# Letting two weight loads run ahead in the GpSimd requantizing loop of an adaLN transformer layer

### What does this kernel compute?

```python
mod = (_silu(c) @ wmod).reshape(8, 6, 1, -1)
sa, ca, ga, sb, cb, gb = (mod[:, i] for i in range(6))
...
h = _layernorm(x) * (1 + ca) + sa            # x: 8 x 2048 x 2048 f32
x = x + ga * _local_attn(h, Wq, Wk, Wv, Wo)  # 16 heads of 128, 4 kv heads, window 512
h = _layernorm(x) * (1 + cb) + sb
gate = silu(q8(h, gate_w) * gate_scale)      # q8(a, w) = a @ w rounded to float8_e4m3
up = q8(h, up_w) * up_scale                  # gate_w, up_w: 2048 x 6144 f32
x = x + gb * (q8(gate * up, down_w) * down_scale)   # down_w: 6144 x 2048 f32
```

### Which lines change?

A step no longer does its load, copy and store in a row. The loop issues the load of step `si` first and then does copy and store of step `si - 2`; it runs two rounds longer to finish the last two. Buffers, semaphores, sizes and the number of operations are the same.

```diff
-    for si, (psrc, dst) in enumerate(pre_steps):
-        par = si % 3
-        lp = si % 2
-        ev("gp", lambda e, psrc=psrc, par=par: e.dma_start(
-            pre8[:, par, :].rearrange("p (c n) -> p c n", n=128), psrc),
-           sc=dPre2[lp], waits=[(c_lau, lau_done.get(si - 3, 0))])
-        ldv = dPre2[lp].n
-        w = [(dPre2[lp], ldv)]
-        if si - 3 in st_done:
-            w.append(st_done[si - 3])
-        ev("gp", lambda e, par=par: e.tensor_copy(
-            preu8[:, par, :].bitcast(U32), pre8[:, par, :].bitcast(U32)),
-           inc=c_lau, waits=w)
-        lau_done[si] = c_lau.n
-        ev("gp", lambda e, dst=dst, par=par: e.dma_start(dst, preu8[:, par, :]),
-           sc=dScr2[lp], waits=[(c_lau, c_lau.n)])
-        st_done[si] = (dScr2[lp], dScr2[lp].n)
+    ld_done = {}
+    NPRE = len(pre_steps)
+    for si in range(NPRE + 2):
+        if si < NPRE:
+            psrc = pre_steps[si][0]
+            par = si % 3
+            lp = si % 2
+            ev("gp", lambda e, psrc=psrc, par=par: e.dma_start(
+                pre8[:, par, :].rearrange("p (c n) -> p c n", n=128), psrc),
+               sc=dPre2[lp], waits=[(c_lau, lau_done.get(si - 3, 0))])
+            ld_done[si] = (dPre2[lp], dPre2[lp].n)
+        sj = si - 2
+        if sj >= 0:
+            dst = pre_steps[sj][1]
+            par = sj % 3
+            lp = sj % 2
+            w = [ld_done[sj]]
+            if sj - 3 in st_done:
+                w.append(st_done[sj - 3])
+            ev("gp", lambda e, par=par: e.tensor_copy(
+                preu8[:, par, :].bitcast(U32), pre8[:, par, :].bitcast(U32)),
+               inc=c_lau, waits=w)
+            lau_done[sj] = c_lau.n
+            ev("gp", lambda e, dst=dst, par=par: e.dma_start(
+                dst, preu8[:, par, :]),
+               sc=dScr2[lp], waits=[(c_lau, c_lau.n)])
+            st_done[sj] = (dScr2[lp], dScr2[lp].n)
```

More of the change, by code:

```diff
@@ L679, in build @@
     st_done = {}
-    for si, (psrc, dst) in enumerate(pre_steps):
-        par = si % 3
-        lp = si % 2
-        ev("gp", lambda e, psrc=psrc, par=par: e.dma_start(
-            pre8[:, par, :].rearrange("p (c n) -> p c n", n=128), psrc),
-           sc=dPre2[lp], waits=[(c_lau, lau_done.get(si - 3, 0))])
-        ldv = dPre2[lp].n
-        w = [(dPre2[lp], ldv)]
-        if si - 3 in st_done:
-            w.append(st_done[si - 3])
-        ev("gp", lambda e, par=par: e.tensor_copy(
-            preu8[:, par, :].bitcast(U32), pre8[:, par, :].bitcast(U32)),
-           inc=c_lau, waits=w)
-        lau_done[si] = c_lau.n
-        ev("gp", lambda e, dst=dst, par=par: e.dma_start(dst, preu8[:, par, :]),
-           sc=dScr2[lp], waits=[(c_lau, c_lau.n)])
-        st_done[si] = (dScr2[lp], dScr2[lp].n)
-    PRE_DONE = None
+    ld_done = {}
[25 more added lines that the diff above has]
+            st_done[sj] = (dScr2[lp], dScr2[lp].n)
     PRE_A, PRE_B = dScr2[0].n, dScr2[1].n
```

### What does the profiler show before the change?

The page is one execution under the profiler, slowest core; times in us unless marked ns, Lnnn a source line. Parts: engine busy times, 40 slices in busy tenths (PEclk is TensorE's granted clock), DMA queues, the critical chain, the costliest instruction groups (busy, mean ns, idle before and its releaser), DMA issues.

```text
span 4848.5 us, 48731 instructions; the slowest of 8 cores (4812.4 to 4848.5 us)
## 1 busy us (share of the span) xinstructions
PE 3305.3 (68%) x16778; PEld 1537.5 (32%) x16778; DVE 800.2 (17%) x1682; ACT 772.0 (16%) x1329; POOL 407.6 (8%) x536
## 2 busy tenths in 40 slices
PE   3342269976666894002998659997769977599866
PEld 0000124444334442001443224443334433244323
DVE  0001320045555202000110021110021100211000
ACT  0000411155555312000100002000020100110000
POOL 0000000022222222222000000000000000000000
PEclk8565579988888997555999878998879988699988
DMA  7678423376767787776222221231122221222311
GB/s 124 118 133 120 123 44 39 36 68 60 59 60 60 73 93 98 61 62 68 75 78 96 70 87 57 79 103 60 68 81 77 79 100 55 80 73 76 107 63 57
DMA packets 476586, 377.75 MB, mean 78 GB/s; under 512 B 384160, under 2 KB 386912, under 8 KB 469952
## 3 DMA queue, kind: packets, MB, share of 16 engines
q0 software_dynamic: 362688, 148.10, 28.5%
q1 hardware_dynamic: 113664, 226.53, 14.5%
HBM read 505.40 MB, written 62.96 MB: 117 GB/s over the span
## 4 chain that ended last, share of the span: by engine, by line
PE 50%; DMA 33%; issue 7%; DVE 4%; POOL 2%; another core or an unknown queue 1%; ACT 1%; POOLq 0%; SPq 0%; DVEq 0%; ACTq 0%
PE PSf L879 14%; PE PSf L809 13%; PE PSf L819 13%; DMA pre<-gw 7%; DMA pre<-uw 7%; DMA pre<-dw 7%; DMA wmodb<-wmod 6%; PE PSf L498 4%; DMA y<-x3p 2%; DMA d<-d_scr 2%; POOL preu L690 2%; PE PSf L310 2%; DMA s_xe<-x 1%; PE PSf L447 1%
## 5 line engine op out<-in xcount | busy, mean ns | idle before, releaser
L809 PE MATMUL PSf<-h,g 128*128 128x512 bf16 x3072 | 703.7, 383 | 361.5 <-DMA g<-g_scr 358.1
L879 PE MATMUL PSf<-fuse,d 128*128 128x512 bf16 x3072 | 702.2, 390 | 233.4 <-DMA d<-d_scr 233.4
L819 PE MATMUL PSf<-h,u8w 128*128 128x512 bf16 x3072 | 694.4, 379 | 0.0
L809 PEld LDWEIGHTS PSf<-h,g 128*128 128x128 fp8e4 x3072 | 302.0, 98 | 731.6 <-issue 375.0
L879 PEld LDWEIGHTS PSf<-fuse,d 128*128 128x128 fp8e4 x3072 | 302.4, 100 | 612.3 <-issue 276.0
L819 PEld LDWEIGHTS PSf<-h,u8w 128*128 128x128 fp8e4 x3072 | 300.1, 98 | 362.9
L836 DVE SCALAR_TENSOR_TENSOR fuse<-PSf,gsus,sy 128x512 bf16<-128x512 f32 x192 | 144.2, 751 | 1611.5 <-ACT sy L831 1611.5
L831 ACT ACTIVATE sy<-PSf,gsus 128x512 bf16<-128x512 f32 x192 | 131.9, 687 | 1164.3 <-PE PSf L819 1164.2
L310 PE MATMUL PSf<-wmodb,csi 128*1 128x512 bf16 x384 | 161.7, 587 | 226.9 <-DMA wmodb<-wmod 212.4
L534 PE MATMUL PSf<-k_fm,q_fm 128*128 128x512 bf16 x256 | 113.9, 445 | 213.5 <-ACT s_p L599 207.5
L574 DVE TENSOR_REDUCE negmax<-PSf 128x1 f32<-128x640 f32 x256 | 209.2, 817 | 222.9 <-PE PSf L540 222.1
(11 more groups left out here) (103 smaller groups left out, 2193.0 us busy)
## 6 DMA issues: line engine op xcount, KB each, us to landing
wmodb<-wmod POOLq DMA_DIRECT2D x64, 768.0 KB, 7.8
g<-g_scr SPq DMA_DIRECT2D x192, 256.0 KB, 2.7
u8w<-u_scr SPq DMA_DIRECT2D x192, 256.0 KB, 3.0
d<-d_scr SPq DMA_DIRECT2D x64, 768.0 KB, 5.3
s_x<-x SPq DMA_DIRECT2D x16, 1024.0 KB, 4.9
s_u<-x SPq DMA_DIRECT2D x16, 1024.0 KB, 6.0
s_xe<-x SPq DMA_DIRECT2D x16, 1024.0 KB, 4.9
y<-x3p SPq DMA_DIRECT2D x64, 256.0 KB, 2.5
```

Source lines behind the costliest of these rows:

```text
L809: ev("pe", lambda e, par=par, kc=kc: e.matmul(bankf(0 + par), g8[:, par, :].rearrange("p (c n) -> p c n", c=16)[:, kc, :].bitcast(F8), h2[ ...
L819: ev("pe", lambda e, par=par, kc=kc: e.matmul(bankf(2 + par), u8w[:, par, :].rearrange("p (c n) -> p c n", c=16)[:, kc, :].bitcast(F8), h2 ...
L879: ev("pe", lambda e, par=par, m=m, dbk=dbk: e.matmul(bankf(dbk), d8[:, par, :].rearrange("p (a n) -> p a n", a=NM)[:, m, :].bitcast(F8), f ...
```

### How long did it take before?

| what | value |
|---|---|
| timed runs, median of 2 | 4902.29 us (4861.15 and 4943.44) |
| the profiled execution's own time | 4850.01 us |
| its span (slowest core, core 4) | 4848.5 us |
| spans of the 8 cores | 4812.4 to 4848.5 us |
| PE busy | 3305.3 us, 68% of the span |
| POOL (GpSimd) busy | 407.6 us, 8% of the span |
| chain that ended last, by engine | PE 50%, DMA 33%, issue 7% |
| in it: DMA `pre` from `gw`, `uw`, `dw` | 7%, 7%, 7% |
| in it: POOL `preu` | 2% |
| PE idle ahead of L809, released by the DMA of `g` from `g_scr` | 358.1 us |

### What was expected?

The prediction took the conversion loop on GpSimd to bound the kernel, with TensorE waiting for its last block. From 4861 us, less 358 (wait), less 3 (clock), plus 15 (attention), it forecast 4515 us, between 4470 and 4585.

### What happened to the run time?

New time over old: 0.9293, so faster.

The changed kernel took 4532.86 us, median of 11 runs (4495.74 to 4935.22), beside 4859.34 us for the kernel before, median of 10 in the same comparison (4844.75 to 5080.41). The ratio is 0.9293 with a 95% interval of 0.9267 to 0.9319: 7.1% faster. The profiled execution took 4509.16 us, with a span of 4507.6 us on core 7, the slowest (before: 4848.5 us on core 4).

What follows compares the result with a forecast made beforehand.

Steps and rivals of the forecast that it cites:

- the loop waits for a landing and not for work: Conversion loop on GpSimd: 3.0 us of own work in a 9.0 us step, the rest waiting for one load, median landing 6.7 us.
- a step comes to 3.4 to 6.5 us: Conversion loop with two loads in flight: a step costs the largest of GpSimd work, half a landing and the DMA need.
- The lower one: Lower bound of a conversion step: half a load's landing, 3.4 us, above the 3.0 us of GpSimd work.
- The upper one: Upper bound of a conversion step: DMA share 0.72 of a 9.0 us step, 6.5 us if all true work.
- The argument that any step up to 6.5 us is enough: Conversion loop: 144 steps end between about 1460 and 1905 us, ahead of 1916.6, so the whole 358 us wait goes.
- TensorE saves 3 us at the start by a higher clock: First feed-forward matmuls: TensorE starts without the half clock of the wait, worth some 3 us; the first 16 took 6.2.
- The allowance of 15 us for attention beside a denser GpSimd: Attention beside the conversion loop: 15 us set against the gain for collisions with a denser GpSimd.
- The sign that the prediction read: Copies of the conversion loop: one takes up to 1.21 us instead of 0.61, so something collides.
- The large term: TensorE's wait before the first feed-forward matmul, for the last converted block: all 358 us go.
- The case for slower: Conversion loop: overlapped loads share a DMA limit, steps stay 9 us, collisions (144 times 0.6 us) hit attention; about 4950 us, chance 0.01.

### Why was the prediction right?

**The main cause.** The kernel got faster because TensorE no longer waits some 358 us for the last converted feed-forward block. Before, the first feed-forward matmul started at 2274.7 us after 358.1 us of idling on the DMA of `g`; after, it starts at 1923 us (1922.7 on the same core) and is released by the second layer norm. The span of that core fell from 4848.5 to 4489.6 us, by 358.9 us. That this is the wait almost to the microsecond is chance: over the eight cores the waits were 353.3 us in mean (345.8 to 358.1) and the spans fell by 345.6; the 7.7 us between them are about what attention lost, 7.2 us in mean. Runs showed the cause both ways. With 96 of the 144 steps put back in a row the wait came back at 176.0 us on that core and the span was 4677.1. With 48 put back the loop ended over 200 us later, but the wait was only 5.6 us and the span 4497.2: lost overlap costs next to nothing until the loop's end passes the second layer norm's. With no overlap at all, but the gate and up matmuls let go as soon as their own blocks were there, the ratio to before was 0.942.

**That the loop waits for a landing and not for work** was right. GpSimd's own 3.0 us a step stayed; the copies went from 9.0 to 5.0 us apart, and what GpSimd still waits for, some 2 us a step, is again a landing. The Trainium skill, "DMA: Bandwidth & Descriptors", section "Rules for kernel authors", says to issue a DMA early, compute, and wait for it late, so that its fixed cost is overlapped; these 9.0 and 5.0 us agree with it, though here a load is overlapped mostly with another load.

**That a step comes to 3.4 to 6.5 us** held, but neither bound was what it was said to be. The lower one took half a landing of 6.7 us. With two loads under way a landing took 9.4 us, whose half is 4.7, and the step was 5.0. The upper one took the DMA share as a limit: 0.72 of 9.0 us is 6.5 us for a step (the steps of that stretch were in fact 8.8 us apart, which gives 6.3). After, the share was 1.32, and 1.32 x 5.0 = 6.6 us: about the same packet time went into a shorter step. It is not a floor, since a share can stand above 1. The argument that any step up to 6.5 us is enough did not need the exact value; the loop ended at 1695.8 us with over 200 us to spare.

**That TensorE saves 3 us at the start by a higher clock** was sized wrong: next to nothing was saved. The first 16 matmuls took 5.5 to 6.2 us before and 5.2 to 6.2 after, on the six cores whose traces hold all of them. In the wait before, the granted clock was 0.50, the lower level (1.2 GHz); but the second layer norm leaves TensorE mostly idle as well. On core 7 after, the granted clock was 0.50 from 1910 to 1923 us and still 0.50 from 1923.0 to 1926.5, where about half of these matmuls ran; only then it was 0.99.

**The allowance of 15 us for attention beside a denser GpSimd** was about twice too large. From the first to the last maximum (L574) attention took 642.6 us after and 635.9 before on core 4, 6.7 us more, and 8.7 more on core 7. The runs show that the denser loop is its cause: over the eight cores attention took 635.3 to 637.7 us before, 635.1 to 637.7 in the two kernels that kept one load at a time beside all of attention (96 steps put back in a row; the earlier gate), 637.7 to 642.0 with 48 steps put back in a row, and 641.4 to 645.2 after. The sign that the prediction read, a copy of 1.21 us instead of 0.61, was a single copy of 144; after, no copy on core 7 took over 0.65. What collides is `s_d`, a small VectorE operation between two SBUF tiles for which matmuls wait: 39 times for 18.5 us on core 7 after, as this view of tile `s_d` shows:

```profile
L584 DVE TENSOR_SCALAR s_d<-id_bf,rsum x256: 253/254/1043, 998.1 to 1642.1; 128x128 bf16<-128x128 bf16 x128
...
  PE PSf L551: 18.5, 39
```

The median of that operation is 254 ns, its longest 1043 ns. On the same core before, the waits were 9.1 us in 17 times. The Trainium skill, "SBUF — State Buffer", section "SBUF: two separate sides", says that VectorE in some modes and GpSimd share a port pair which one locks for a whole instruction while the other is blocked. The trace agrees, as the timeline of the kernel after on core 7 shows:

```profile
1093.04 1.15 POOL L687 DMA_DIRECT2D pre<-gw  x1 [2.48 <-DMA pre<-gw]
1093.15 1.03 DVE L584 TENSOR_SCALAR s_d<-id_bf,rsum 128x128 bf16<-128x128 bf16 x1 [0.17 <-DVE rsum L581]
...
1094.18 0.62 POOL L699 COPY preu<-pre 128x512 uint32<-128x512 uint32 x1
...
1094.44 0.44 PE L551 MATMUL PSf<-s_d,s_p 128*128 128x128 bf16 x5 [0.40 <-DVE s_d L584]
```

The `s_d` began just after GpSimd began to issue a load and ended with it. So did all the long ones: of 256, 59 took over 0.3 us, each began while GpSimd issued a load or copied, and each ended within 0.1 us of the end of a load's issue (37) or of a copy (22). Before, 25 took over 0.3 us. That it is this port pair and nothing else between the two engines is not shown by a run.

**The sum.** 4861 less 358, less 3, plus 15 gave 4515 us; 0.9293 x 4859 is 4516. That it fits to 1 us is luck: with nothing for the clock and 7 us for attention it would be 4510, and the 358 is the longest wait of the eight cores. The large term and its mechanism were right, and the small ones were off by 3 and by 8 us. The case for slower, a step that stays at 9 us and a collision in every step, needed a DMA limit that held already before the change. That was not so: from 1200 to 1300 us, beside attention, the engines moved 107 GB/s instead of 59.

### What carries over to other kernels?

When a background loop feeds a gate, look at the wait at the gate: here it was the most that a faster loop could bring, less some 7 us that the denser loop cost the work beside it, and all of it came as soon as the loop ended before the other thing that the gate needs. So estimate the end of the loop against the end of that other work, rather than the exact pace. A gate that asks for less (here the 96 steps that the first matmuls need, instead of all 144) brought most of the same time without a faster loop, but the rest of the wait, 84 to 87 us, showed at the next gate, and the loop's last third, now beside other loads, slowed from 8.8 to 10.0 us a step.

### What was not expected of the hardware?

- The DMA share of a window can stand above 1: 1.32 in the loop after. Beside attention, where the steps before were (1399.9 - 968.6) / 47 = 9.2 us apart, share times step was 0.69 x 9.2 = 6.3 us before and 6.6 after, while the engines went from 59 to 107 GB/s; so a share of 0.69 had not meant that 69% of what the engines can do was used.
- Two casting loads under way together landed in 9.4 us each, where one alone took 6.7; a step was 5.0 us, not the 3.4 of an unchanged landing. The stores of the loop slowed more: in the median they landed in 2.4 us before and in 7.7 after, beside the two loads. It cost nothing here, since only the end of the loop waited for a store (2.0 us ahead of the last one on core 7).
- The same overlapped step took 5.1 us beside attention, 5.7 beside the output projection and the second layer norm with their own loads, and (2091.5 - 1855.0) / 47 = 5.0 us where, with 96 steps in a row, the last 48 ran mostly beside an idle TensorE. One load at a time cost 10.0 us a step beside the feed-forward loads, where it was (2261.5 - 1849.5) / 47 = 8.8 us with TensorE mostly waiting.
